# SyncE's results ahead of its rows with a lead of three pairs; attention's values on two PSUM banks; the last batch's sums placed earlier

### What does this kernel compute?

```python
x  = L0_attn_x                       # 4 x 1024 x 128, float32
xn = _layernorm(x, axis=-1)
# attention: one head of 128; keys with col <= row + 1 are masked
scores = where(col <= row + 1, -1e9, (Q @ K.T) / sqrt(128))
attn_out = softmax(scores) @ V @ wo + bo
# experts: t = rmsnorm(xn) * norm_scale; g = t @ gate_w.T + gate_b
vals, idx = top_k(g, 4);  w = softmax(vals)
h   = swiglu(t @ w1[e].T + b1[e])    # 128 -> 256 -> 128, clipped at 7
ffn = sum over the 4 experts e of w[e] * (h @ w2[e].T + b2[e])
return xn + attn_out + ffn
```

### What was edited?

In SyncE's loop the row loads run three pairs ahead (`LEAD`) and not eight (`NP`); each step waits for its pair's transposes, then stores results and counts landed stores, and only then loads rows. In the attention stage the values matmuls of block i write `o_ps_t` or `rt_ps_t` in turn, and wait for the add of block i - 2 and not of block i - 1. VectorE's sums of the last batch are placed so that the eight are done after the bias adds; the other batches keep one sum at each of eight places.

```diff
+LEAD = 3
...
                 sp.reg_alu(half_reg, need_reg[pair], 1, ALU.max)
-
-                upto(sp, xg_ps, n - NP + 1)
                 sp.wait_ge(dispatched, half_reg)
...
-            for n in range(NP):
+            for n in range(LEAD):
                 load_rows(n)
             sp.wait_ge(cleared, 16 * 4)
             for n in range(PAIRS):
-                if is_pair(n + NP):
-                    load_rows(n + NP)
+
+                sp.wait_ge(xg_ps, n + 1)
                 if n % 2 and n >= 5:
                     keep((n - 5) // 2)
                 if n % 2 and n >= 9:
                     landed((n - 9) // 2)
+                if is_pair(n + LEAD):
+                    load_rows(n + LEAD)
...
                 else:
-                    upto(pe, acc_done, BT * c + i)
+                    upto(pe, acc_done, BT * c + i - 1)
                 nb = BT - i
+                bank = (o_ps_t, rt_ps_t)[i % 2]
                 for j in range(nb):
-                    last = pe.matmul(o_ps_t[:, 0:D], probT[:, i % 2, P * j:P * j + P], v[:, i + j, :],
+                    last = pe.matmul(bank[:, 0:D], probT[:, i % 2, P * j:P * j + P], v[:, i + j, :],
...
-                    last = pe.matmul(o_ps_t[:, 0:D], vs_pad[:], ident[:], start=False, stop=True)
+                    last = pe.matmul(bank[:, 0:D], vs_pad[:], ident[:], start=False, stop=True)
...
-                dve.scalar_tensor_tensor(xs[:, t, :], o_ps_t[:, 0:D], rden[:, k:k + 1], xs[:, t, :], ALU.mult, ALU.add)\
+                dve.scalar_tensor_tensor(xs[:, t, :], (o_ps_t, rt_ps_t)[k % 2][:, 0:D], rden[:, k:k + 1], xs[:, t, :], ALU.mult, ALU.add)\
...
+            def beside(c, m):
+
+                at = (0, 1, 2, 3, 5, 7, 8, 8, 8) if c == BATCHES - 1 else range(9)
+                sums(8 * c + at[m], 8 * c + at[m + 1])
+
             def attend(c, r):
                 row_max(c, 2)
-                sums(8 * c + 0, 8 * c + 0 + 1)
+                beside(c, 0)
...
                 add_attention(c, 6)
                 add_attention(c, 7)
...
-                sums(8 * c + 7, 8 * c + 7 + 1)
+                beside(c, 7)
```

More of the change, by code:

```diff
@@ L1369, in _ @@
                 aside(n)
+            def beside(c, m):
+                at = (0, 1, 2, 3, 5, 7, 8, 8, 8) if c == BATCHES - 1 else range(9)
+                sums(8 * c + at[m], 8 * c + at[m + 1])
             def attend(c, r):
                 row_max(c, 2)
-                sums(8 * c + 0, 8 * c + 0 + 1)
+                beside(c, 0)
                 row_max(c, 3)
                 add_attention(c, 0)
-                sums(8 * c + 1, 8 * c + 1 + 1)
+                beside(c, 1)
                 row_max(c, 4)
                 add_attention(c, 1)
-                sums(8 * c + 2, 8 * c + 2 + 1)
+                beside(c, 2)
                 row_max(c, 5)
                 add_attention(c, 2)
-                sums(8 * c + 3, 8 * c + 3 + 1)
+                beside(c, 3)
                 row_max(c, 6)
                 add_attention(c, 3)
-                sums(8 * c + 4, 8 * c + 4 + 1)
+                beside(c, 4)
                 row_max(c, 7)
@@ L1389, in attend @@
                 add_bias(c, 1)
-                sums(8 * c + 5, 8 * c + 5 + 1)
+                beside(c, 5)
                 add_attention(c, 4)
                 add_attention(c, 5)
-                sums(8 * c + 6, 8 * c + 6 + 1)
+                beside(c, 6)
                 add_attention(c, 6)
```

### What did one profiled run look like?

How to read it: one execution, slowest core, us unless ns; L and a number is a source line. 1 busy time by engine, 2 the same in 40 slices (tenths; PEclk the granted TensorE clock), 3 DMA queues, 4 the chain that set the end, 5 groups by cost and what they waited for, 6 DMA issues and landing times. The chain is left out here.

```text
span 421.7 us, 9022 instructions
## 1 busy us (share of the span) xinstructions
PE 323.7 (77%) x2181; PEld 270.6 (64%) x2181; DVE 282.2 (67%) x1064; ACT 250.2 (59%) x657; POOL 261.1 (62%) x283
## 2 busy tenths in 40 slices
PE   4365934598791959396987779899989989989963
PEld 3254822487691959396877668747847847866853
DVE  5986578478681858464999997815555665665563
ACT  1659705987672848378787779765436445535520
POOL 4037677777777777772077777777777777770000
PEclk9865585999986898977999999999999999999995
DMA  5999996445543635354455574432112212121210
GB/s 164 414 397 407 402 309 178 138 132 175 154 149 108 194 114 180 107 171 135 140 160 163 139 187 134 130 91 55 53 52 56 52 50 58 51 79 43 67 50 25
DMA packets 72355, 61.81 MB, mean 147 GB/s; under 512 B 9169, under 2 KB 62834, under 8 KB 72050
## 3 DMA queue, kind: packets, MB, share of 16 engines
q1 hardware_dynamic: 61810, 43.42, 32.3%
q0 software_dynamic: 8192, 16.79, 13.6%
q10 hardware_dynamic: 2304, 1.05, 0.9%
HBM read 27.61 MB, written 33.62 MB: 145 GB/s over the span
## 5 line engine op out<-in xcount | busy, mean ns | idle before, releaser
L441 POOL DMA_INDIRECT slots<-tt,pos x128 | 127.6, 997 | 60.2 <-issue 36.0
L697 PE MATMUL big<-prob,probT 128*128 128x128 f32 x640 | 93.2, 292 | 34.6 <-issue 27.0
L697 PEld LDWEIGHTS big<-prob,probT 128*128 128x128 f32 x640 | 84.6, 206 | 38.4 <-issue 32.9
L460 POOL DMA_INDIRECT tt<-ys,back x64 | 67.7, 1058 | 37.7 <-issue 37.1
L1331 DVE TENSOR_SCALAR prob<-big,b_s 128x128 f32<-128x128 f32 x160 | 55.1, 344 | 27.8 <-PE big L697 24.1
L460 POOL DMA_INDIRECT fetched_s<-ys,back x64 | 61.4, 960 | 19.5 <-issue 18.9
L706 PE MATMUL mid<-w_s,probT 128*128 x320 | 56.9, 304 | 10.1 <-DVE probT L1341 9.1
L706 PEld LDWEIGHTS mid<-w_s,probT 128*128 128x128 f32 x320 | 44.9, 203 | 20.0 <-issue 18.9
L893 ACT COPY probT<-w_s 128x256 f32 x160 | 55.9, 398 | 0.0
L1333 DVE TENSOR_SCALAR prob<-big,b_s 128x128 f32<-128x128 f32 x160 | 54.6, 341 | 0.2
L899 ACT COPY ye<-mid 128x256 f32<-128x256 f32 x80 | 29.7, 371 | 32.1 <-SPq L357 25.4
(11 more groups left out here) (198 smaller groups left out, 473.4 us busy)
## 6 DMA issues: line engine op xcount, KB each, us to landing
ys<-fetched_s SPq DMA_DIRECT2D x4, 2560.0 KB, 24.4
xg<-slots SPq DMA_DIRECT2D x160, 64.0 KB, 1.9
ys<-ye SPq DMA_DIRECT2D x40, 256.0 KB
w_s<-w SPq DMA_DIRECT2D x1, 4096.0 KB, 14.5
xs<-x SPq DMA_DIRECT2D x4, 512.0 KB, 5.0
w_s<-w SPq DMA_DIRECT2D x1, 2048.0 KB, 18.9
slots<-tt,pos POOLq DMA_INDIRECT x128, 4.7
out<-xs SPq DMA_DIRECT2D x8, 256.0 KB, 2.3
```

Of the source, the lines that this page charges most:

```text
L441: pool.indirect_dma_start(slots, bass.IndirectOffsetOnAxis(pos[:, n:n + 1], 0), tt[:, n // K, :], None).then_inc(scattered[h], 16)
L460: pool.indirect_dma_start(fetched_row(4 * i + j), None, ys, bass.IndirectOffsetOnAxis(back[:, n:n + 1], 0))\
L697: last = pe.matmul(big[:, n % 2, at:at + P], wx[:, n % 2, i, P * w:P * w + P], xgT[:, n % 2, P * i:P * i + P], start=True, stop=True)
```

### How long did it take before?

| what | before |
| --- | --- |
| median of 3 runs (lowest to highest) | 423.13 us (421.57 to 423.87) |
| the profiled execution, its own time | 424.15 us |
| its span in the profile | 421.7 us |
| TensorE (PE) busy | 323.7 us, 77% |
| VectorE (DVE) busy | 282.2 us, 67% |
| ScalarE (ACT) busy | 250.2 us, 59% |
| GpSimd (POOL) busy | 261.1 us, 62% |
| PE busy from 120 to 180 us / 210 to 270 us | 39.8 us / 51.4 us |
| PE busy from 300 to 390 us / 390 to 422 us | 83.6 us / 21.8 us |

### Faster or slower?

Faster: a run takes 1.6% less time than it did.

| what | before | after |
| --- | --- | --- |
| median (runs) | 422.75 us (4) | 416.02 us (4) |
| lowest to highest | 421.57 to 423.87 us | 414.36 to 417.43 us |
| ratio after to before, 95% interval | | 0.9838 [0.9808, 0.9868] |
| the profiled execution, its own time | 424.15 us | 415.08 us |
| its span | 421.7 us | 413.3 us |

The gain is 6.7 us by the medians.

What follows compares the result with a forecast made beforehand. It took SyncE's in-order row loads awaiting GpSimd's dispatches, a nearly full TensorE in attention, and VectorE-TensorE alternation in the tail as limits. Terms of 4, 4.5 and 3 sum to 11.5 us, 10 kept: 413.0 us, range 406.0 to 420.5.

Steps and rivals of the forecast that it cites:

- Expert stage, forecast 4 us: Expert stage: results no longer wait behind row loads stalled on GpSimd's dispatch; 4 to 5 us, taken as 4 us.
- head start: Expert stage: TensorE is two pairs further ahead at the last dispatch that still stalls, worth 4 to 5 us.
- about two pairs earlier: Expert stage: before, ye stopped TensorE about two pairs short of where the new order stops it.
- less some row latency: Expert stage: deduction for row latency that takes the 4 to 5 us gain to 4 us.
- The rival, rows that come late in the steady stretch: Expert stage, 200 to 275 us: 0.4 us on some 32 pairs costs 13 us, about 426 us; slower given 0.07.
- The first three batches, forecast 4.5 us: Attention: with two banks, block 5's values wait for block 3's add, not block 4's; 4.5 us over three batches.
- they can begin about 1.5 us earlier: Attention, each batch: block 5's values start about 1.5 us sooner, the bias adds still holding the projection ahead of them.
- Tail, forecast 3 us: Tail, VectorE and TensorE alternating from 411.18: one sum moved earlier and one round of waiting overlapped give about 3 us.
- with that sum placed earlier: Tail: moving the sum left behind the last add at 417.38, ending near 418.96; part of about 3 us.

### Why the time came out close to the forecast while its terms did not

The kernel was forecast at 413.0 us, 10 us faster, and measured 416.02 us, 6.7 us faster. The direction and the three places (expert stage, batches, tail) were right. In the profiled executions they gave 4.25, 2.15 and 3.6 us where 4, 4.5 and 3 were forecast; that this adds up to the forecast 10 us is chance. The main cause of the gain is the second PSUM bank for attention's values: alone it made the kernel 4.8 us faster (421.61 to 416.84 us, ratio 0.9857 [0.9814, 0.9900]). SyncE's part alone (results ahead of rows, lead of three) gave 3.0 us (422.51 to 419.49 us, ratio 0.9932 [0.9891, 0.9972]), and the moved sums alone nothing (ratio 1.0026 [0.9992, 1.0059]).

- **Expert stage, forecast 4 us: the net was near, by two errors that cancel.** The head start was put at two pairs, because before, a full ye (the buffer of results) had stopped TensorE "about two pairs earlier". That was too small: at the dispatch near 175 us the changed kernel had 38 results and the one before 34, and the 40th came 6.7 us sooner. What was taken off for rows that come late ("less some row latency", 4 to 5 us made 4) was too small as well: by the end 4.25 us were left in the profile. What took most of the rest was SyncE's loading of registers ahead of the rows of every eighth pair, 2.0 us each time, which a lead of eight had hidden; with that reload moved behind the previous row load, the last result came 6.4 us sooner than before and the kernel took 411.47 us. The Trainium skill (Runtime: NRT & Kernel Launch, Instruction fetch mechanics) puts the register loads that the runtime adds around a kernel at about 200 ns per register. Here, inside the kernel and from on-chip memory, 24 registers took 2.0 us, some 83 ns each; the measurement decides.
- **The rival, rows that come late in the steady stretch, was real but small.** It was priced at 0.4 us on each of 32 pairs. What came was 18.4 us of waiting for rows, 13.5 us of it before 180 us, where GpSimd's dispatches set the pace, and between 200 and 255 us four stalls of 1.6, 0.3, 1.0 and 2.0 us, the three long ones at the first of eight pairs, for which SyncE loads its registers anew. The head start over the kernel before fell only from 6.9 us at the 48th result to 4.25 us at the last. With the reload moved there was no wait for rows after 180 us, so a lead of three was long enough for the transfers themselves.
- **The order alone does not free the results; the shorter lead has to come with it.** With results placed ahead of rows but a lead of eight, ScalarE still waited 20.2 us and the kernel took as long as before (0.9999 [0.9967, 1.0032]). Whether the lead would do it without the order was not run. The forecast named both and did not separate them.
- **The first three batches, forecast 4.5 us, measured 2.15 us: the step that failed is "they can begin about 1.5 us earlier".** It was said of the values of block 5, which no longer wait for the add of block 4. From the start of block 3's values to that of block 5's it was 7.07 us before (336.33 to 343.40) and 6.38 us after (333.07 to 339.45), so 0.7 us. I had seen that the bias adds hold the projection ahead of these values, but did not take the projection's own length from the trace. It is 1.98 us, and it ends just before they begin. The right price stood in the trace of before, in TensorE's idle time ahead of the values matmuls that is put down to the add. Middle of one batch of before (timeline, last bracket: idle before, releaser):

```profile
338.52 1.13 PE L603 MATMUL o_ps_t<-v,probT 128*128 128x128 f32 x8 [0.25 <-DVE xs L1074]
...
340.79 1.98 PE L549 MATMUL big<-xnT,wqkv_s 128*128 128x512 f32 x4 [0.92 <-DVE xs L1084]
...
343.40 0.91 PE L603 MATMUL o_ps_t<-v,probT 128*128 128x128 f32 x6 [0.52 <-DVE xs L1074]
```

  The projection started at 340.79 us and left room for 0.5 us, not 1.5 us. 0.25 + 0.52 us is 0.77 us, and a batch became 0.76 us shorter.
- **Tail, forecast 3 us, measured 3.6 us, but by the bank and not by the sum.** The tail runs from the values of block 3 of the last batch to the end. TensorE's waits for adds in it, before:

```profile
406.36 1.13 PE L603 MATMUL o_ps_t<-v,probT 128*128 128x128 f32 x8 [0.25 <-DVE xs L1074]
...
411.18 1.62 PE L603 MATMUL o_ps_t<-v,probT 128*128 128x128 f32 x6 [2.27 <-DVE xs L1074]
413.63 1.20 PE L603 MATMUL o_ps_t<-v,probT 128*128 128x128 f32 x4 [0.83 <-DVE xs L1074]
415.66 0.76 PE L603 MATMUL o_ps_t<-v,probT 128*128 128x128 f32 x2 [0.83 <-DVE xs L1074]
```

  The tail went from 17.5 to 13.8 us with the banks alone, to 13.9 us with banks and sums, and stayed at 17.5 us with the sums alone. The step "with that sum placed earlier" bought nothing: it lengthens VectorE's chain ahead of the last adds by what it takes off behind them. The waits shown are 4.2 us, but that this is near 3.7 us is in part luck. With the banks alone the values of block 6 still wait 1.71 us for an add, and over the whole tail TensorE's idle time between its matmuls fell by 2.3 us. Another 1.5 us came from the matmuls themselves, half of it from those of block 5: they took 1.62 us before, at a granted clock of 0.50 (1.2 GHz) after an idle time of 2.27 us, and 0.84 us with the banks alone, at 1.00 (2.4 GHz) after one of 1.06 us. In the changed kernel the clock there was 1.00 although TensorE had waited 2.28 us, so the runs do not show when it falls. The forecast had no term for the clock. The Trainium skill (PSUM — Partial Sum Buffer, Summary: rules for kernel authors) advises matmuls that run while PSUM is read to write another bank; the tail of 13.8 us with the second bank, 17.5 us without, agrees with it.

Open: why both parts together measured 6.7 us where SyncE's part alone (3.0 us) and the attention part alone (4.8 us, 422.51 to 417.72 us) add up to 7.8 us. The interval of the measured ratio, 5.6 to 8.1 us, takes in both. The profiled execution of the changed kernel lost 1.6 us to a lower clock between the stages, and those of its parts alone did not. Whether that is tied to the change or to that execution was not tried.

### What carries over to other kernels?

Price a removed wait by the idle time that the trace puts ahead of the instruction it held, and not by the distance between its old and its new releaser: what else stands in front takes over. In the batches this gives the gain (0.77 us read, 0.76 us measured). Where the instructions run at the lower clock, and where a wait for an earlier add remains, as in the tail, it is no more than a first figure. When one in-order queue both brings inputs and frees outputs, its lead should be as long as the transfers need and not longer, because whatever blocks the furthest input blocks every output behind it; here only leads of three and eight were run. With a short lead, look for work that comes once in several steps, such as reloading registers, and put it where the queue is idle.

### What did the runs show of the hardware that was not expected?

- Loading 24 registers on SyncE took 2.0 us more between two DMA issues (2.32 us in place of 0.34 us), and the profile shows it only as a gap.
- The same six values matmuls of block 5 in the tail took 1.62 us at a granted clock of 0.50 and 0.84 us at 1.00.
- The granted clock of TensorE fell to 0.86 from 268 to 272 us and 0.71 from 272 to 276 us in the profiled execution of the changed kernel, and eight projection matmuls took 5.54 us in place of 3.92 us. In the execution with SyncE's part alone TensorE had waited as long ahead of the same projection (1.09 and 0.66 us, here 1.08 and 0.66 us), and the clock stayed at 1.00.
